# Router logits with the router weights stationary in four column groups of the array

### What is the reference?

```python
x = x + _L0_attn_ref(_layernorm(x), ...)          # recurrence, 32 sequences of 64 tokens
x = x + _L0_xattn_ref(_layernorm(x), ...)         # attention over context and new keys
# mixture, x here is the normed input
inh = sigmoid(x @ Wr / temperature)               # [tokens, 8]: the router
weights = golden_weights(inh)                     # zone, distance, ranks, normalised
gate = einsum('btd,edf->betf', x, Wg)             # 8 experts
up = einsum('btd,edf->betf', x, Wu)
e_out = einsum('betf,efd->betd', silu(gate) * up, Wd)
out = einsum('bte,betd->btd', weights, e_out)
```

### Which lines change?

The router's weights are padded on the host with zero columns from 8 to 32 per half of the channels. A product now has `w_r` as the stationary operand and 128 tokens of `x3t` as the moving one; tile t of a block uses array columns 32t to 32t+31, so that the logits lie as [32t + expert, token] in the first 128 columns of bank 4. ScalarE copies them to `logits` in SBUF, TensorE transposes that once per block into the columns behind, and `route_tanh` reads from there.

```diff
+LOGIT = 32
-        w_r = sb("w_r", [P, C, E])
+        w_r = sb("w_r", [P, C, LOGIT])
+        logits = sb("logits", [P, P])
 ...
+            def take_logits(b):
+                rows = LOGIT * TILES[b]
+                act.wait_ge(router_done.sem, router_done.at(b, 1))
+                act.activation(logits[0:rows, :], pS[0][0:rows, 0:P], ACT.Copy).then_inc(logits_taken.sem, 1)
+
             def route_tanh(b):
-                act.wait_ge(router_done.sem, router_done.at(b, 1))
+                act.wait_ge(logits_done.sem, logits_done.at(b, 1))
 ...
-                act.activation(inside[:, 0:tiles], pS[0][:, 0:tiles * E].rearrange("p (t e) -> p t e", e=E), ACT.Tanh,
+                act.activation(inside[:, 0:tiles], pS[0][:, P:P + LOGIT * tiles].rearrange("p (t e) -> p t e", e=LOGIT)[:, :, 0:E],
+                               ACT.Tanh,
 ...
             def router(b):
 ...
-                for t in range(TILES[b]):
-                    product(pS[0][:, E * t:E * t + E], lambda k: x3t[:, k, chunk(t)], lambda k: w_r[:, k, :],
-                            router_done.sem if t == TILES[b] - 1 else None)
+                for k in range(C):
+                    for t in range(TILES[b]):
+                        last = pe.matmul(pS[0][LOGIT * t:LOGIT * t + LOGIT, 0:P], w_r[:, k, :], x3t[:, k, chunk(t)],
+                                         start=(k == 0), stop=(k == C - 1))
+                last.then_inc(router_done.sem, 1)
+
+            def logits_transpose(b):
+                rows = LOGIT * TILES[b]
+                pe.wait_ge(logits_taken.sem, logits_taken.at(b, 1))
+                pe.transpose(pS[0][:, P:P + rows], logits[0:rows, :], ident[0:rows, 0:rows]).then_inc(logits_done.sem, 1)
 ...
-        "w_router": flat(lay_rows(v["L0_ffn_Wr"])),
+        "w_router": flat(np.pad(lay_rows(v["L0_ffn_Wr"]), ((0, 0), (0, 0), (0, LOGIT - v["L0_ffn_Wr"].shape[1])))),
```

The program orders of all engines are changed with it: many calls stand elsewhere. On TensorE around the first three routers, on VectorE at the start and on the queue of loads:

```diff
 # TensorE, first block
-            for c in range(2):
-                k_context(1, c)
+            k_context(1, 0)
             resid(0, 0)
             t1(1)
-            v_context(1, 0)
             xr(1, 0)
 ...
             attend(0)
-            for c in range(2):
-                y(1, c)
+            k_context(1, 1)
+            v_context(1, 0)
+            y(1, 0)
+            t3(0)
             v_context(1, 1)
-            t3(0)
             router(0)
+            logits_transpose(0)
+            y(1, 1)
             for c in range(2):
                 half_of_gate_up(0, c)
 ...
-            for c in range(2):
-                half_of_gate_up(3, c)
+            for c in range(2):
+                resid(2, c)
             router(1)
-            for c in range(2):
-                resid(2, c)
             down(3)
             t1(3)
-            for c in range(2):
-                half_of_gate_up(4, c)
+            logits_transpose(1)
+            half_of_gate_up(4, 0)
+            xr(3, 0)
             t2(2)
 ...
             down(6)
-            for c in range(2):
-                xr(4, c)
+            xr(4, 0)
+            logits_transpose(2)
+            xr(4, 1)
 # VectorE, start
             ln_statistics(0, 0)
+            softplus_argument()
             normalize(0, 0)
             rest_of_w_xy(0)
 ...
-            softplus_argument()
             decay_argument()
+            decay_series()
             for c in range(2):
                 conv(0, 0, c)
             conv(0, 0, 2)
             conv(0, 0, 3)
-            rest_of_w_xy(1)
+            decay_rates()
             for c in range(2):
                 conv(0, 1, c)
             conv(0, 1, 2)
             conv(0, 1, 3)
-            decay_series()
-            decay_rates()
+            rest_of_w_xy(1)
 # loads
-            sp_eng.wait_ge(s_wxy_lo, 2)      # now inside load_expert(0)
             load_expert(0)
             load_context(1)
             load_expert(1)
-            load_context(2)
             load_expert(2)
             load_expert(3)
+            load_context(2)
+            load_expert(4)
             load_context(3)
-            load_expert(4)
             load_context(4)
```

### What does the profiler show before the change?

The page is one execution under the profiler, slowest core; times in us unless marked ns, Lnnn a source line. Parts: engine busy times, 40 slices in busy tenths (PEclk is TensorE's granted clock), DMA queues, the critical chain, the costliest instruction groups (busy, mean ns, idle before and its releaser), DMA issues.

```text
span 448.9 us, 6927 instructions
## 1 busy us (share of the span) xinstructions
PE 424.7 (95%) x2544; PEld 359.9 (80%) x2544; DVE 256.9 (57%) x648; ACT 238.3 (53%) x375; POOL 176.8 (39%) x161
## 2 busy tenths in 40 slices
PE   2978779999999999999999999999999999999996
PEld 1836469776887768888898889889898898999886
DVE  3766768778589577865556667532443323424324
ACT  2763993589665995578835635431422324224321
POOL 1131522264623404153274245362642635417362
PEclk9969988999999999999999999999999999999999
DMA  7612030010300011001010001020020020200602
GB/s 252 217 47 72 1 118 1 1 70 0 119 2 1 1 34 61 1 18 53 2 72 1 1 0 72 2 70 1 0 72 0 1 72 0 72 1 1 188 1 70
DMA packets 8833, 19.85 MB, mean 44 GB/s; under 512 B 992, under 2 KB 5600, under 8 KB 8800
## 3 DMA queue, kind: packets, MB, share of 16 engines
q1 hardware_dynamic: 8224, 18.88, 12.4%
q10 hardware_dynamic: 576, 0.54, 0.5%
HBM read 17.32 MB, written 2.10 MB: 43 GB/s over the span
## 4 chain that ended last, share of the span: by engine, by line
PE 89%; ACT 3%; DMA 2%; DVE 2%; issue 2%; POOLq 0%; SPq 0%; DVEq 0%; ACTq 0%
PE bank L1009 64%; PE bank L1001 17%; PE bank L1060 3%; PE bank L1022 2%; PE bank L1139 1%; PE bank L1157 1%; DMA w_raw<-w_xy 1%; DMA ctx_in<-ctx_t 1%; DVE xc L1502 1%; ACT vs L617 1%; PE bank L1146 0%; ACT a L578 0%; POOLq L90 0%; ACT L578 0%; ACT tnh L583 0%
## 5 line engine op out<-in xcount | busy, mean ns | idle before, releaser
L364 POOL TENSOR_TENSOR h_lo<-h_raw,h_hi 128x512 fp32r<-128x512 f32 x64 | 82.7, 1304 | 180.8 <-ACT h_hi L673 180.8
L1009 PE MATMUL bank<-x3t_hi,w_hi 128*128 128x512 f32 (+1 forms) x320 | 114.4, 358 | 1.6 <-ACT vs L617 0.7
L1009 PE MATMUL bank<-x3t_lo,w_hi 128*128 128x512 f32 (+1 forms) x320 | 112.2, 351 | 0.0
L1009 PE MATMUL bank<-x3t_hi,w_lo 128*128 128x512 f32 (+1 forms) x320 | 112.2, 351 | 0.0
L1642 DVE TENSOR_TENSOR h_raw<-bank,h_raw 128x512 f32<-128x512 f32 x64 | 43.8, 688 | 94.8 <-ACT h_raw L669 78.9
L669 ACT ACTIVATE h_raw<-bank 128x512 f32<-128x512 f32 x64 | 38.0, 597 | 98.4 <-PE bank L1009 98.2
L1009 PE MATMUL bank<-w_hi,h_hi 128*128 128x256 f32 x256 | 73.0, 285 | 0.1
L1653 DVE SCALAR_TENSOR_TENSOR x_all<-bank,combine,x_all 128x256 f32<-128x256 f32 x128 | 55.5, 478 | 30.5 <-PE bank L1009 30.2
L1009 PE MATMUL bank<-w_lo,h_hi 128*128 128x256 f32 x256 | 71.5, 279 | 0.0
L1009 PE MATMUL bank<-w_hi,h_lo 128*128 128x256 f32 x256 | 71.5, 279 | 0.0
L1009 PEld LDWEIGHTS bank<-x3t_hi,w_hi 128*128 128x128 f32 x320 | 61.6, 192 | 10.3 <-issue 3.5
(11 more groups left out here) (130 smaller groups left out, 606.4 us busy)
## 6 DMA issues: line engine op xcount, KB each, us to landing
w_raw<-w_experts SPq DMA_DIRECT2D x14, 768.0 KB, 4.4
out<-x_all SPq DMA_DIRECT2D x8, 256.0 KB, 5.3
x_all<-x SPq DMA_DIRECT2D x1, 1792.0 KB, 12.4
ctx_in<-ctx_t SPq DMA_DIRECT2D x3, 512.0 KB, 4.6
w_raw<-w_xy SPq DMA_DIRECT2D x2, 256.0 KB, 6.1
w<-w_stage ACTq DMA_DIRECT2D x1, 512.0 KB, 6.2
w_att<-w_attention SPq DMA_DIRECT2D x1, 512.0 KB, 7.0
ctx_in<-ctx_t SPq DMA_DIRECT2D x2, 256.0 KB, 5.3
```

The costliest lines, as they stand in the source:

```text
L364: pool.tensor_tensor(hidden(h_lo, n, f), hidden(h_raw, n, f), hidden(h_hi, n, f).bitcast(F32), ALU.subtract).then_inc(hlo_done.sem, 1)
L1009: last = pe.matmul(dst, p(k), q(k), start=(n == 0), stop=(n == 3 * C - 1))
```

### What were the times without the change?

| what | value |
|---|---|
| time, median of 3 runs | 448.37 us (447.62 to 448.77) |
| the profiled execution's own time | 450.58 us |
| its span in the profile | 448.9 us |
| TensorE matmul busy | 424.7 us (95%), 2544 records |
| TensorE weight load busy | 359.9 us (80%) |
| VectorE busy | 256.9 us (57%) |
| ScalarE busy | 238.3 us (53%) |
| GpSimd busy | 176.8 us (39%) |
| TensorE's share of the chain that ended last | 89% |

### What was expected?

TensorE was taken as the bound, busy 424.7 of 448.9 us. Router 7.8 - 3.2 - 0.7 = 3.9 us saved, reorderings 0.3: 448.4 - 3.9 - 0.3 = 444.2 us, between 440.5 and 448.0.

### Did it help?

The kernel now needs 0.73% more time.

| what | after | beside it |
|---|---|---|
| time, median of 7 runs | 451.66 us (451.12 to 453.47) | before, 7 runs: 448.77 us (447.31 to 450.03) |
| ratio after to before | 1.0073 | 95% interval 1.0051 to 1.0095 |
| the profiled execution's own time, its span | 451.17 us, 449.5 us | |
| TensorE matmul busy | 422.5 us (94%) | 2.2 us less than before |
| VectorE, ScalarE, GpSimd busy | 256.3, 239.9, 178.5 us | |

The forecast was 444.2 us; the change costs 2.9 us instead.

A forecast was written before the change was run, and what follows sets the result against it.

The forecast's parts named there:

- The sum: Whole kernel: 448.4 us, less 3.9 for the router and 0.3 for the reorderings, gives 444.2 us.
- The reorderings cancel, or gain a little: New orders of work and loads: gains and added waits about cancel, 0.3 us off the time.
- The 2.5 us of waiting ahead of the first router: TensorE's wait for x3t: second half of y and two context products now fill it, credited with 1 us.
- the half of y that was also counted: Second half of y, counted with two context products as filling the x3t stretch; together given 1 us.
- The feared growth of the wait for the loaded context: TensorE's 3.3 us context wait may grow by about 1 us, as w_y's low part is made later on VectorE.
- TensorE time taken out there comes off the end nearly in full: From 90 us on TensorE hardly idles, so work removed there shortens the kernel nearly in full; 3.9 us net saved.
- The router's busy time: TensorE's 64 router records: 7.8 us before, 3.2 us after at 50 ns each.
- bounds of 32 and 60: Per router record: four quarters side by side might reach 32 ns, issue and loads may hold them nearer 60.
- The five transposes: New TensorE transposes of the logits, 141 ns each, add 0.7 us.
- The rival named for a slower kernel: Quarters run serially at 114 ns (7.3 us), transposes add 0.7, context wait grows 2: 450.6 us; slower given 0.10.
- I count no wait: Longer route to tanh (copy, transpose): TensorE has work placed into it everywhere, so no wait is added.

### Why was the prediction wrong?

The forecast was 4.2 us less, the measured outcome is 2.9 us more, and three parts carry it. The moved buffers cost about 2 us: with them back at their old addresses the changed kernel took 449.25 in place of 451.66 us (2.4 less), and 704 unused bytes in the kernel before cost 1.7. The new program orders cost 2.4 us: with the orders alone, at the old addresses, the kernel took 451.17 us against 448.75 before. The router gives back 1.9 us of that (451.17 to 449.25, known to about 1.4 us): 2.4 + 2.4 - 1.9 = 2.9. Orders and router together come to nothing that the runs can tell (449.25 against 448.75 us, ratio 0.9985 to 1.0029), so the moved buffers make the kernel slower, and the orders take the gain that was forecast.

**The sum had no term for addresses.** It went from the router's saving and the reorderings straight to the end time. The change lengthens one buffer and adds another ahead of h_hi and h_lo, the stationary operands of the experts' second products, and these products, which it does not touch, went from 117 to 120 ns each. There are 768 of them, so about 2 us, 216.0 to 218.2 us by their groups. Moving h_hi and h_lo alone by 64 bytes, to 96 bytes past a multiple of 128 as before, gave the old rate back and 1.9 us. The Trainium skill's page "SBUF — State Buffer", section "Operand start alignment", lets an fp32 operand start at any multiple of 4 bytes and says that this is about legality, not speed. Both starts ran here, and they differ by 2.5% in pace.

**"The reorderings cancel, or gain a little" (-0.3 us) missed by 2.7 us, known to about 1 us.** The forecast looked at the waits that the new orders remove. The 2.5 us of waiting ahead of the first router, for the copy x3t, did go: one context product covers it now (the half of y that was also counted stands behind the router). TensorE idled 1.1 in place of 3.1 us between 60 and 90. The feared growth of the wait for the loaded context did not come (3.3 to 3.2 us). But the places from which work was taken, and VectorE's order behind its start, were not followed. A context product that was taken away uncovers a wait of 1.6 us for the second block's transposes, and a convolution is waited for 2.0 in place of 1.0 us: idle time between 15 and 60 rose from 7.0 to 10.1 us. Behind 90 us a block's last convolution steps on VectorE now stand behind another block's norm or accumulations, and TensorE waits for them at the recurrence's gates (1.9 us): idle time between 90 and 230 us rose from 0.9 to 3.1 us, and to 2.7 with the orders alone. With these convolution steps put ahead one wait of 0.8 us vanished, and one of 1.1 came back as 1.25 us for another operand; the time fell by 1.3 us, which the runs do not separate from nothing. So which calls make up the 2.4 us is read from the waits and not shown by a run.

**"TensorE time taken out there comes off the end nearly in full" did not hold.** The step rested on TensorE hardly idling after 90 us. 3.9 us were to come off; in the new orders 1.9 did (0.5 to 3.3 by the two intervals). TensorE's idle time between 90 and 230 us is 2.7 us with the old router and 3.2 with the new one in these orders; that is 0.5 of the missing 2.0 us, and the rest stays open. With the router alone in the old orders idle time behind 90 us rose too: from 0.2 to 1.3 us between 150 and 230 and from nothing to 0.4 between 230 and 300. That a TensorE with less to do there comes earlier to work which the other engines have not finished is a reading that fits; no run tests it.

**The router's busy time was right.** Its products were put at 3.2 us and measured 3.2 (7.8 before); the 50 ns for a record was a choice between bounds of 32 and 60, so its exact hit is luck. The five transposes were put at 0.7 us, and one of them lengthened its stretch by 0.11. The rival named for a slower kernel, that the four quarters run one after another, did not come: a record of four quarters took 50 ns where a full-width one takes 114 for as many columns, 2.3 times as fast. The Trainium skill's page "TensorE: Matmul & The Clock Gate", section "Part 3: Packing small matmuls — row/col tiling", gives a measured 2.38x for three column tiles of 512 moving columns. The trace is close to that, with four tiles of 128.

**"I count no wait" for the longer path to the tanh**, which now leads through a copy and a transpose, nearly held for the changed orders, with 0.4 us of waiting for the logits copy. It does not hold by itself: with the router alone in the old orders the kernel was 1.4 us slower than before. The tanh came later, VectorE held a scan back for it, and TensorE waited 1.84 us for what followed. In that placement the longer path costs more than the router saves; it was the only one tried in the old orders.

### What carries over to other kernels?

A buffer that grows or is added moves every buffer behind it: put new ones last, or compare the rates of the products that were not touched before explaining anything else. When orders change with an edit, run them alone; follow the queue of the engine that feeds the bottleneck over the whole kernel, not just at the waits that are to go. A cheaper step on the busiest engine is worth its busy time only as long as the others stay ahead of it.

### What did the runs show of the hardware?

Where a stationary f32r operand starts can change the pace of its products: with 256 moving columns, 24 took 2.80 us when h_hi and h_lo start 96 bytes past a multiple of 128, and 2.87 us at 32 past one, in the same instructions at the same clock. The effect followed the address in both directions and with only these two buffers moved; whether their distance from the moving weights is what counts stays open. A stationary operand in plain f32 showed nothing of the kind: x2t (the transposes of the second norm) moved by the same 704 bytes when unused bytes were put in alone, and its 64 records with the moving operand vo took 15.4 us in both kernels. The records of the f32r weight loads hardly differ (48.2, 48.1 and 48.1 us for each 256 before; 48.2, 48.6 and 47.9 after), so they do not tell how it comes about.
